# Layer 1's aggregation: the high part's two terms as one 512-column product

**Trace summary.** One profiled execution on the slowest core, in us unless ns is written; L12 is line 12 of the kernel. 1 busy time (PEld: TensorE's weight loads), 2 busy tenths in 40 slices (PEclk: granted clock), 3 DMA queues, 4 the chain that ended last, 5 costly groups with the idle time before them and its releaser, 6 DMA issues.

```text
span 566.4 us, 13362 instructions; the slowest of 8 cores (562.3 to 566.4 us)
## 1 busy us (share of the span) xinstructions
PE 552.5 (98%) x5128; PEld 470.0 (83%) x5128; DVE 431.4 (76%) x911; ACT 376.9 (67%) x782; POOL 227.2 (40%) x193
## 2 busy tenths in 40 slices
PE   7999999999999999999999999999999999999996
PEld 5768788888884999988899788888888599899886
DVE  3679999999978676563377999999997867546165
ACT  2679999999987344050357999999998744201152
POOL 0548545454045155000373844545503624601042
PEclk8999999999999999999999999999999999999999
DMA  7767722210240000000577212130222000000002
GB/s 199 172 179 182 220 76 49 87 49 29 76 151 0 1 2 1 2 0 1 115 196 273 96 43 91 33 101 2 77 77 76 1 2 1 1 1 1 0 2 74
DMA packets 20706, 38.78 MB, mean 68 GB/s; under 512 B 4576, under 2 KB 11488, under 8 KB 20640
## 3 DMA queue, kind: packets, MB, share of 16 engines
q1 hardware_dynamic: 20640, 37.90, 23.4%
HBM read 24.39 MB, written 2.10 MB: 47 GB/s over the span
## 4 chain that ended last, share of the span: by engine, by line
PE 83%; ACT 6%; SPq 6%; DMA 2%; DVE 1%; issue 1%; POOL 0%; DVEq 0%; ACTq 0%
PE psum L1620 15%; PE psum L1506 12%; PE psum L1507 12%; PE psum L1508 12%; PE psum L1635 9%; PE psum L1576 8%; PE psum L1698 5%; ACT row L852 4%; PE psum L1589 2%; PE psum L1722 2%; PE psum L1738 2%; ACT pT L863 2%; SPq L504 2%; SPq L496 1%; PE psum L1543 1%; PE psum L1639 1%
## 5 line engine op out<-in xcount | busy, mean ns | idle before, releaser
L1175 DVE CUSTOM_DVE_ANT_0 row<-psum,adj_sided,we_neg 128x1024 f32<-128x1024 f32 x120 | 151.2, 1277 | 1.8 <-PE psum L1576 0.9
L852 ACT ACTIVATE row<-row,neg_max 128x1024 f32<-128x1024 f32 x128 | 146.6, 1146 | 2.1 <-DVE neg_max L1175 2.1
L1620 PE MATMUL psum<-ident,row 128*128 128x128 f32 x1024 | 133.2, 273 | 2.0 <-DVE pT L1193 1.7
L1620 PEld LDWEIGHTS psum<-ident,row 128*128 128x128 f32 x1024 | 115.9, 141 | 17.3 <-issue 7.6
L1193 DVE COPY pT<-psum 128x512 f32<-128x512 f32 x128 | 86.9, 681 | 10.8 <-PE psum L1620 10.5
L704 POOL TENSOR_SCALAR adj_sided<-adj_n 128x1024 f32<-128x1024 f32 x15 | 55.0, 3667 | 94.1 <-DVE neg_max L1175 72.0
L1576 PE MATMUL psum<-ks,qs 96*128 96x512 f32 x256 | 86.5, 437 | 2.4 <-DMA qs<-q_lo 1.1
L657 POOL TENSOR_TENSOR rstd<-var_e,nhalf 128x4 f32<-128x4 f32 (+2 forms) x26 | 27.3, 1053 | 127.0 <-DVE minus_mean L1133 73.6
L863 ACT ACTIVATE pT<-psum 128x512 f32<-128x512 f32 x128 | 72.5, 592 | 3.4 <-PE psum L1620 2.0
L1506 PE MATMUL psum<-z_lo,adjT_hi 128*128 128x256 f32 x256 | 74.4, 291 | 0.0
L1508 PE MATMUL psum<-z_hi,adjT_lo 128*128 128x256 f32 x256 | 72.4, 283 | 0.0
(11 more groups left out here) (176 smaller groups left out, 1007.8 us busy)
## 6 DMA issues: line engine op xcount, KB each, us to landing
adjT_raw<-in_adj_turned_dram SPq DMA_DIRECT2D x8, 1024.0 KB, 5.6
adj_n<-in_adj_dram SPq DMA_DIRECT2D x7, 1024.0 KB, 7.8
ks<-k_hi SPq DMA_DIRECT2D x32, 128.0 KB, 2.4
qs<-q_hi SPq DMA_DIRECT2D x52, 64.0 KB, 2.4
ks<-k_lo SPq DMA_DIRECT2D x16, 128.0 KB, 2.4
x<-in_x_dram SPq DMA_DIRECT2D x2, 1024.0 KB, 6.2
qs<-q_lo SPq DMA_DIRECT2D x26, 64.0 KB, 2.3
out_dram<-y_out SPq DMA_DIRECT2D x3, 512.0 KB, 4.9
```

The lines of the kernel that those rows point to most:

```text
L852: nc.scalar.activation(row[:, u % ROW_SLOTS, :], row[:, u % ROW_SLOTS, :], ACT.Exp, scale=-1.0, bias=neg_max[:, u:u + 1], accum_out=row_su ...
L1175: nc.vector.tensor_tensor_reduce(row[:, n % ROW_SLOTS, :], score_pair(n), tile, we_neg[:, h:h + 1], 3e38, ALU.add, ALU.min, neg_max[:, n:n ...
L1620: last = nc.tensor.transpose(pT_bank(k)[:, i * P:(i + 1) * P], row[:, u % ROW_SLOTS, j * P:(j + 1) * P], ident)
```

**Starting point.**

- median of 3 runs: 568.21 us (567.87 to 570.55)
- the profiled execution, its time: 568.16 us
- its span on the slowest core: 566.4 us
- spans of the 8 cores: 562.3 to 566.4 us
- granted TensorE clock, the 8 cores: 0.993 to 0.998
- busy: TensorE (PE) / VectorE (DVE) / ScalarE (ACT) / GpSimd (POOL): 98% / 76% / 67% / 40%
- chain that ended last: PE / ACT / DMA queue of SyncE: 83% / 6% / 6%
- layer 1's aggregation on PE, first batch element: from 183.35 us to about 207.8 us

**Computes.**

```python
xn = (x - mu) * rsqrt(var + LN_EPS) * gamma + beta
s_out = rsqrt(sum(adj, axis=1))          # 0 where the sum is 0
s_in = rsqrt(sum(adj, axis=2))
A_norm = s_out[:, :, None] * adj * s_in[:, None, :]
neighbor = einsum('bij,bjf->bif', eye - A_norm, xn)
pre = xn @ W_self + neighbor @ W_neigh
x = layernorm(x + softplus(pre))
```

**Patch.** For tiles 0 to 6 the products of the adjacency's high part with `z_lo` and with `z_hi` become one 512-column product, with `z_hi` and `z_lo` in one buffer. The sum of the high-by-high and low-by-high terms lands in the left half of the bank, the high-by-low term in the right half. VectorE adds the right half to `pre` first, then handles the previous tile's softplus sum, then adds the left half. Tile 7 stays as it was.

```diff
+        z_both = at("z_both", m + 32 * KB, [P, 2, NT, D], F32R)
+        z_hi, z_lo = z_both[:, 0, :, :], z_both[:, 1, :, :]
...
                     dve.wait_ge(agg_ps.sem, agg_ps.at(b, t + 1))
+                    if t < NT - 1:
+                        nc.vector.scalar_tensor_tensor(pre[:, t, :], bank[AGG_BANK[t % 4]][:, D:2 * D], ns_out[:, t:t + 1],
+                                                       pre[:, t, :], ALU.mult, ALU.add).then_inc(pre_low.sem, 1)
+                    if t >= 1:
+                        add_softplus(t - 1)
+                    if t < NT - 1:
+                        dve.wait_ge(pre_low.sem, pre_low.at(b, t + 1))
                     nc.vector.scalar_tensor_tensor(pre[:, t, :], bank[AGG_BANK[t % 4]][:, 0:D], ns_out[:, t:t + 1], pre[:, t, :],
                                                    ALU.mult, ALU.add).then_inc(pre_done.sem, 1)
-                    if t >= 1:
-                        add_softplus(t - 1)
...
+                def aggregate_apart(dst, t, z_ready=None):
+                    half, rws = t // TPH, slice(t % TPH * P, (t % TPH + 1) * P)
+                    for j in range(NT):
+                        if z_ready is not None:
+                            pe.wait_ge(z_ready.sem, z_ready.at(b, j + 1))
+                        if j == NT - 1:
+                            nc.tensor.matmul(dst[:, 0:D], adjT_lo[:, half, j, rws], z_hi[:, j, :], start=False, stop=False)
+                        last = nc.tensor.matmul(dst, adjT_hi[v][:, half, j, rws], z_both[:, :, j, :],
+                                                start=j == 0, stop=j == NT - 1)
+                        if j < NT - 1:
+                            nc.tensor.matmul(dst[:, 0:D], adjT_lo[:, half, j, rws], z_hi[:, j, :], start=False, stop=False)
+                    return last
...
-                    aggregate(bank[AGG_BANK[t % 4]][:, 0:D], t, True, z_lo_done[0] if t == 0 else None).then_inc(agg_ps.sem, 1)
+                    if t < NT - 1:
+                        last = aggregate_apart(bank[AGG_BANK[t % 4]], t, z_lo_done[0] if t == 0 else None)
+                    else:
+                        last = aggregate(bank[AGG_BANK[t % 4]][:, 0:D], t, True)
+                    last.then_inc(agg_ps.sem, 1)
```

More of the change, by code:

```diff
@@ L236, in gnn_stack_kernel @@
         y_out = [at("y_out0", m + 64 * KB, [P, TPH, D], F32), at("y_out1", m + 60 * KB, [P, TPH, D], F32)]
-        z_hi = at("z_hi", m + 32 * KB, [P, NT, D], F32R)
-        z_lo = at("z_lo", m + 40 * KB, [P, NT, D], F32R)
+        z_both = at("z_both", m + 32 * KB, [P, 2, NT, D], F32R)
+        z_hi, z_lo = z_both[:, 0, :, :], z_both[:, 1, :, :]
         z3_hi_first = at("z3_hi_first", x0_at, [P, TPH, D], F32R)
@@ L402, in gnn_stack_kernel @@
         agg_ps = tally("agg_ps", NT)
+        pre_low = tally("pre_low", NT - 1)
         pre_done = tally("pre_done", NT)
```

**Estimate beforehand.** TensorE was taken to set the pace; its 1.1 to 1.3 us saving was mostly cancelled by VectorE's added 0.48 us pass, leaving 0 to 0.2 us per batch element: 568.0 us, no measurable change, range 566.8 to 569.3.

**After the run.** New time over old: 1.0082, so slower.

The changed kernel takes 573.36 us (median of 8 runs, 570.67 to 574.8). Against the kernel before, run on the same chips, the ratio is 1.0082, with a 95% interval of 1.0056 to 1.0108: slower by about 4.7 us of 568.2 (3.2 to 6.1). Executions in which the cores of one die or both ran at a lower granted clock, up to 644 us long, are left out of all ratios, and of the medians of the experiments.

What follows compares the result with a forecast made beforehand.

Steps and rivals of the forecast that it cites:

- What bounds the stage, and the gain of the wide product: Layer 1's aggregation: TensorE sets the pace; 112 merged products save about 0.01 us each, 1.1 to 1.3 us in all.
- The added pass fits into the idle time: Aggregation tiles: VectorE's 1.28 us idle holds the added pass, 0.48 us, and ScalarE's exposed absolute value, 0.4 to 0.6 us.
- Tile 7 and all behind it unchanged: Transposes ahead of tile 7 start within 0.1 or 0.2 us of before, so tile 7 and all behind it are unchanged.
- The strongest way to the other side: Added pass and exposed wait outrun VectorE's slack over tiles 3 to 6; transposes 0.7 us late per element, giving 569.6 us.
- What was not in the sum at all: The sum was 0 to 0.2 us saved per batch element, with tile 7 and all behind it unchanged.

Runs made afterwards that it cites:

- the five variants: Before with new order, 1.0057; before with 144 TensorE waits, 1.0032; changed with old order, 1.0043; changed with 112 more instructions, 1.0046; changed with both, 1.0019.
- the three kernels with the shifted fetches: The changed kernel, 1.0082; the changed kernel with the order put back, 1.0043; the kernel before with 144 further TensorE instructions, 1.0032.
- the four kernels without it: The kernel before, 1; before with the new order alone, 1.0057; changed with TensorE's program at old length, 1.0046; changed with order and length undone, 1.0019.

**Why the prediction was wrong.**

The change made the kernel slower by 0.82% (interval 0.56% to 1.08%), about 4.7 us; no measurable change was forecast. Two causes together account for it. Inside layer 1 VectorE's new order, together with its further pass, costs 2.5 us on every core; the order alone, put into the kernel before, costs 1.85 of them. At the start of the second batch element some 2 us of the metric come from where TensorE's shortened program is fetched: shifting the fetches alone, in the kernel before, costs 1.8 us.

**What bounds the stage, and the gain of the wide product.** The prediction took TensorE to set the pace, and put the 112 merged products at 1.1 to 1.3 us, from 0.12 us for a 256-column product and 0.23 for a 512-column one. Without its wait TensorE needed 20.22 us for tiles 0 to 6 (21.24 less 1.02 us idle, core 0) where it had needed 20.54: 0.32 us per element, 0.64 in all, so 0.006 us per merged product instead of 0.01. The direction was right, the term about twice too large, and all of it was given back as waiting.

**The added pass fits into the idle time.** This is the first step that failed. The prediction held that VectorE's 1.28 us of idle time ahead of a tile hold the added pass and the wait for ScalarE's absolute value, and that the normalised rows xn, which TensorE transposes ahead of tile 7, would come as before, since tile 4 starts earlier by about the length of the added pass. Taken per tile the two do fit, barely: VectorE's round became 2.73 us (pass to pass, the 0.56 us wait for ScalarE in it) against TensorE's 2.84 (2.88 before, less 8 times 0.006). But VectorE starts tile 0 4.8 us after TensorE does, held by its preparation of the adjacency's low part. Before, it caught up by tile 2. With 0.1 us of slack per tile it never does, so it reached tile 4 14.9 us after the first product, as before, where the prediction had it 0.4 to 0.5 us earlier. The transposes ahead of tile 7 came 0.66 us later in the first element and 0.30 in the second, and TensorE stood idle there for 1.0 and 0.6 us. The 0.36 us between the two elements are a pause of VectorE that is told below. With the two passes made one after the other and the softplus sum behind them, as in the old order, tile 4 did start 0.3 us earlier and the delay was 0.13 us per element. With the new order alone, in the kernel before, it was nothing in the first element and 0.29 in the second, where that pause fell. So this part takes both: the further pass, and the order that exposes the 0.56 us of waiting for ScalarE.

**Tile 7 and all behind it unchanged.** This is the second step of the prediction that failed, and the larger part of the loss inside layer 1. The products of tile 7 are unchanged, but VectorE's order is not: the previous tile's sum now goes first there too, with no second pass to make use of it. The last tiles' normalised rows come 0.8 us later, and the second group of transposes 0.72 us later, in each element. With only this order put into the kernel before, that stretch went from 6.09 to 6.84 us in both elements, and the sum inside layer 1 was 1.85 us.

**The strongest way to the other side.** The prediction named, as the way in which it might fail, that the added pass and the exposed wait outrun VectorE's slack and the delay piles up from tile to tile, and gave it 569.6 us. A delay ahead of the transposes is there, 0.66 and 0.30 us where 0.7 per element was said. But it does not pile up: VectorE's round is shorter than TensorE's, and what counts is its late start, and in the first element the pause. This way was held unlikely, and it lacks both tile 7 and the fetches of TensorE's program.

**What was not in the sum at all.** The prediction put everything behind layer 1 at nothing. The change takes 112 instructions per element out of TensorE's program. Its fetches of 16 KB then fall in other places: one on the k copies and one on or near the q copies that SyncE issues for the second element. A k issue that takes 0.6 us takes 1.3 to 2.0 us there, the q copies start later, and TensorE waits 2.6 us for them on the slowest core. Behind that wait the granted clock stands at 0.50 for a while (1.2 GHz) and attention takes 1.6 us longer on this core alone. These are 4.3 us on that core; it had entered layer 1 1.7 us ahead of the core that was slowest before, so the metric grew by less. The kernel before, with nothing but 144 idle instructions added to TensorE's program, was slower by 0.32% (0.14% to 0.50%), about 1.8 us. With the changed kernel's TensorE program made as long as before, the slow k issue was gone on all 8 cores, and the stretch to the first scores was 11.3 to 11.7 us again. With this and the order both undone the ratio was 1.0019 (0.9997 to 1.0041).

Both fetches take part, by the traces of the two kernels and of the five variants. The first q copy is issued 0.02 us after the last k copy has landed, on all 56 cores, so late k issues are passed on: it stands 5.9 us into the stretch to the first scores on average of the 24 cores with a fetch at the k copies (4.3 to 8.0) and 5.0 us on the 32 without (3.7 to 7.5). From there to the first scores, on the cores where these come late, it takes 5.3 us on 7 of 8 cores without a fetch at the q copies and 5.7 on the eighth, and 5.7 to 7.4 us on all 18 with one. No run moved one fetch without the other.

The Trainium skill, "Runtime: NRT & Kernel Launch", section on instruction fetch mechanics, says that a sequencer refills its memory in blocks of 16 KiB, 256 instructions, through a DMA queue of its own. The trace agrees: the packets are of 16 KB, and in the aggregation of layer 2 they stand 15.6 us apart (224.1 and 239.7 us before), which is about 128 weight loads and 128 products at 0.12 us. The same section of the Trainium skill has the crossing of a block as mostly hidden. For TensorE itself that holds here; for another engine's DMA issue it does not, since all 24 cores of the three kernels with the shifted fetches show a slowed issue within 0.3 us of the packet. There the measurement decides.

**What to carry to other kernels.**

Idle time per tile is not slack by itself: ask also how late the engine starts the loop, and how fast it can catch up with what is left of its idle time. When an operation is moved ahead of another to fill a wait, look for the wait it had been hiding and for the last turn of the loop, where the move has nothing to fill. A change of an engine's instruction count moves its fetches all the way to the end; when two traces differ at a place that the change doesn't touch, compare the instruction packets' times with slow DMA issues, and pad the program to its old length before judging the change itself. Where an engine waits longer than before, look at the granted clock behind the wait too.

**What the runs showed of the hardware.**

- A 16 KB fetch of TensorE's program beside a DMA issue of SyncE lengthens that issue from 0.58 to 0.60 us to 1.0 to 2.2 us. This was seen among the first 12 k issues on all 24 cores of three kernels with the fetch there, and on none of the 32 cores of the four kernels without it. It is not the only thing that does so: of the next 12 issues, behind the issue of a 1 MB load, the longest takes 0.7 to 2.2 us by core over the seven kernels, with no such packet beside it. Which resource a fetch and an issue share is not shown.
- A copy that is already issued can land late beside such a fetch: on core 5 after, a q copy landed 3.6 us after its issue with the packet 0.6 us behind the issue, where the same copy before took 2.0 us.
- TensorE's granted clock fell to 0.5 (1.2 GHz) on five cores, each behind a wait of 2.1 to 2.7 us for the q copies, all in the three kernels with the shifted fetches; the next products stepped by 0.43 us instead of 0.21, and attention took 1.4 to 2.9 us longer. On the 51 other cores, which waited less there, it stayed at full speed.
- Idle semaphore waits between TensorE's products cost nothing measurable: with 112 further instructions per element in the aggregation, the median stretches of layer 1 were equal to 0.01 us.
- VectorE paused for about 0.4 us in one place on every core (after, ahead of a softplus sum at 200.18 us on core 3), long after what it waited for by the profile was done: ScalarE's last record for that tile ends 0.47 us earlier (200.23 against 200.70 us on core 0). An 8 KB packet on the other instruction queue follows some 0.7 to 1 us later, there and at the like pause in the second element of the kernel before with the new order alone. It may be a fetch of VectorE's own program; that was not tested. By the difference of the two elements (0.66 against 0.30 us) it makes 0.36 us of the 2.5.
